# Full array rows for two small products, and six more zero products, in the opening of a scan kernel on 8 cores

**Profile.** One profiled execution on the slowest core, in us unless ns is written; L12 is line 12 of the kernel. 1 busy time (PEld: TensorE's weight loads), 2 busy tenths in 40 slices (PEclk: granted clock), 3 DMA queues, 4 the chain that ended last, 5 costly groups with the idle time before them and its releaser, 6 DMA issues.

```text
span 150.2 us, 2754 instructions; the slowest of 8 cores (147.4 to 150.2 us)
## 1 busy us (share of the span) xinstructions
PE 109.8 (73%) x538; PEld 70.6 (47%) x540; DVE 126.8 (84%) x302; ACT 99.3 (66%) x232; POOL 87.9 (59%) x86
## 2 busy tenths in 40 slices
PE   5599999999560039143955786578999999999960
PEld 1244333333110012113844765466458778879950
DVE  2456988988999999999899879998999989487872
ACT  3025858657999986999998997739048862432350
POOL 4304603399999999794997996999633000021043
PEclk9999999999996555555699689999999999999998
DMA  3740002999993895479100007793000000000002
GB/s 76 142 162 0 2 0 29 149 336 297 286 406 137 234 359 247 170 202 343 38 0 0 2 0 63 61 105 58 4 2 0 0 0 4 2 0 0 7 0 70
DMA packets 7260, 15.00 MB, mean 100 GB/s; under 512 B 534, under 2 KB 5270, under 8 KB 6220
## 3 DMA queue, kind: packets, MB, share of 16 engines
q1 hardware_dynamic: 7244, 14.83, 36.8%
HBM read 14.47 MB, written 0.36 MB: 99 GB/s over the span
## 4 chain that ended last, share of the span: by engine, by line
PE 47%; ACT 23%; issue 12%; DVE 11%; DMA 2%; ACTq 1%; POOL 1%; DVEq 0%; POOLq 0%; SPq 0%
PE HT L1044 9%; PE G L1056 7%; DVE hs L1305 5%; PE HT L879 5%; ACT Y L748 4%; PE Y L846 4%; PE HT L856 3%; ACT HT L734 3%; PE HT L911 2%; DMA gates<-tap_line 2%; PE CB L1056 2%; PE G L846 2%; DVE hc L1326 2%; ACT CB L748 2%; ACT G L748 2%
## 5 line engine op out<-in xcount | busy, mean ns | idle before, releaser
L562 POOL TENSOR_TENSOR db<-dtu,b_bc 128x1024 f32<-128x1024 f32 x9 | 21.2, 2377 | 1.7 <-DMA b_bc<-b_rows 1.7
L846 PE MATMUL Y<-fw,hc 128*128 128x128 f32 x128 | 20.9, 300 | 0.0
L846 PEld LDWEIGHTS Y<-fw,hc 128*128 128x128 f32 x128 | 17.4, 158 | 2.6 <-issue 1.3
L596 POOL TENSOR_TENSOR db<-dtu,b_bc 128x768 f32<-128x768 f32 x9 | 16.6, 1855 | 1.3 <-DVE dtu L1250 1.3
L1044 PE MATMUL HT<-xn1T,w_sb 128*128 128x384 f32 (+1 forms) x64 | 16.5, 383 | 0.3 <-ACT xn1T L771 0.3
L734 ACT ACTIVATE early<-dt,rw 128x128 f32<-128x128 f32 (+1 forms) x40 | 16.0, 466 | 0.0
L800 ACT ACTIVATE hT<-HT 128x384 f32<-128x384 f32 x16 | 7.8, 490 | 9.8 <-PE HT L1044 9.8
L1305 DVE TENSOR_TENSOR_SCAN hs<-HT,db 128x770 f32<-128x770 f32 x8 | 14.0, 1751 | 0.3 <-issue 0.3
L1305 DVE TENSOR_TENSOR_SCAN hs<-early,G 128x770 f32<-128x770 f32 x7 | 12.3, 1750 | 2.2 <-ACT db_last L829 1.5
L1056 PE MATMUL G<-w_sb,hT 128*128 128x128 f32 x96 | 12.8, 278 | 0.0
L502 POOL TENSOR_TENSOR rs_r<-rs_r,neg_half 128x3 f32<-128x3 f32 (+1 forms) x2 | 1.4, 708 | 18.3 <-DVE rs_r L1100 18.3
(11 more groups left out here) (221 smaller groups left out, 279.3 us busy)
## 6 DMA issues: line engine op xcount, KB each, us to landing
b_bc<-b_rows SPq DMA_DIRECT2D x6, 1024.0 KB, 9.3
w_sb<-w SPq DMA_DIRECT2D x2, 1024.0 KB, 18.7
b_bc<-b_rows SPq DMA_DIRECT2D x2, 512.0 KB, 6.8
b_bc<-b_rows SPq DMA_DIRECT2D x3, 256.0 KB, 5.3
trow<-c_rows SPq DMA_DIRECT2D x4, 192.0 KB, 7.7
rw<-rest_w SPq DMA_DIRECT2D x1, 513.5 KB, 6.5
dtu<-c_rows SPq DMA_DIRECT2D x1, 512.0 KB, 11.6
u_own<-c_rows SPq DMA_DIRECT2D x1, 512.0 KB, 15.1
```

What stands on the lines that cost most here:

```text
L562: last = gp.tensor_tensor(halves(big(db, s)), halves(dtu[BEFORE][:, :]), b_bc[:, s * T:(s + 1) * T].unsqueeze(1).to_broadcast([P, H, T]), ...
L596: gp.tensor_tensor(halves(flat_db(n))[:, :, 1:], of_sub(dtu[OWN], j), part(b_bc[:, s * T:(s + 1) * T], j).unsqueeze(1).to_broadcast([P, H, ...
L846: return mm(dst, src, first("ident"), start=start, stop=stop, is_transpose=True)
```

**Starting point.**

| | before |
|---|---|
| device time, median of 3 executions | 152.5 us |
| the profiled execution's own time | 152.18 us |
| span of its slowest core (core 4) | 150.2 us |
| spans of its 8 cores | 147.4 to 150.2 us |
| mean granted TensorE clock, by core | 0.849 to 0.893 |
| TensorE busy on core 4 | 109.8 us (73%) |
| VectorE busy on core 4 | 126.8 us (84%) |
| ScalarE, GpSimd busy on core 4 | 99.3 us (66%), 87.9 us (59%) |

**Reference program.**

```python
xn = x * rsqrt(mean(x**2) + eps) * norm_scale
u, z = split(xn @ in_proj_w + in_proj_b)                 # 256 channels each
u = silu(causal_conv1d(u, conv_kernel) + conv_bias)      # 4 taps
dt = (u @ dt_in_w + dt_in_b) @ dt_out_w + dt_out_b + dt_bias   # rank 64 -> 256 channels
dt = clip(softplus(dt), 0.001, 0.1)
b, c = tanh(u @ b_proj_w + b_proj_b), tanh(u @ c_proj_w + c_proj_b)   # 16 states each
# scan over tokens: h[d, s] = exp(dt[d] * a[d, s]) * h[d, s] + dt[d] * u[d] * b[s]
y = sum_s(h[d, s] * c[s]) + u * d_skip
x = x + layernorm(attn(layernorm(x))); x = x + layernorm(moe(layernorm(x)))
```

**Patch.** The zeroed rows 64 to 127 of `dtr` and rows 0 to 63 of `bcT[BEFORE]` let two products use all 128 array rows: the step-size product (its weights already have zeros in rows 64 to 127) and the spread of state 0's B row (the column of the identity that picks row 64 is used whole). The results are the same. Four zero products are added to the six in front, and two behind the transpose of the own tokens.

```diff
--- before.py
+++ after.py
@@ -517,6 +517,7 @@
             gp.memset(c3[0:B_AT, :], 0.0)
             gp.memset(neg_half[:, :], -0.5)
             gp.memset(bcT[OWN][0:rank, :], 0.0)
+            gp.memset(bcT[BEFORE][0:rank, :], 0.0)
             gp.memset(act_const[:, 0:1], o1)
             gp.memset(act_const[:, 1:2], o2)
             gp.memset(u_plain[:, T:T + HALO], 0.0)
@@ -894,17 +895,18 @@
             def spread_b_first():
                 pe.wait_ge(bc_taken, 1)
                 pe.wait_ge(rank_taken, 1)
-                mm(GB[:, :], first("ident", B_AT, 1)[B_AT:B_AT + states, :].to_broadcast([states, P]), bcT[BEFORE][B_AT:B_AT + states, :],
+                mm(GB[:, :], first("ident", B_AT, 1).to_broadcast([P, P]), bcT[BEFORE][:, :],
                    start=True, stop=True).then_inc(b_first, 1)
 
             def project_dt(c):
                 pe.wait_ge(rank_taken, c + 1)
+                pe.wait_ge(ones_ready, 1)
                 for h in range(H):
-                    mm(half(GU[c], h), rest("w_dt", h * P, P)[0:rank, :], dtr[0:rank, :],
+                    mm(half(GU[c], h), rest("w_dt", h * P, P), dtr[:, :],
                        start=True, stop=True).then_inc(dtx_done, 1)
 
             pe.wait_ge(warm_ready, 1)
-            keep_clock(6, half(Y, 1))
+            keep_clock(10, half(Y, 1))
             pe.wait_ge(line_loaded, 16)
             pe.wait_ge(ones_ready, 1)
             for k in range(0, taps * inner, T):
@@ -916,6 +918,7 @@
             project_u(BEFORE, 1)
             keep_clock(2, half(Y, 1))
             transpose_x(OWN)
+            keep_clock(2, half(Y, 1))
             project_rcb(BEFORE)
             keep_clock(5, half(Y, 1))
             project_dt(BEFORE)
@@ -1180,6 +1183,7 @@
                                                first("nscale"), first("win", 0, inner), ALU.mult, ALU.mult)
 
             ve.memset(tap_row, 0.0).then_inc(row_cleared, 1)
+            ve.memset(dtr[rank:P, :], 0.0)
             ve.memset(tap_ones, 1.0).then_inc(ones_ready, 1)
             stats_x(BEFORE)
             dve.wait_ge(rows_loaded, 16)
```

**Forecast.** The prediction took the slowest core to set the time, with its opening bound mostly by TensorE's order of products. Cores 4 and 7 would gain, leaving others at 149.0 us slowest: 152.2 - 1.2 = 151.0 us, range 149.6 to 152.5.

**After the run.** New time over old: 0.990, so faster.

The changed kernel takes 150.64 us (median of 5 executions, 150.61 to 151.17) against 152.09 us of the kernel before: a ratio of 0.990, with a 95% interval of 0.9874 to 0.9927. The profiled execution took 150.64 us itself, with a span of 149.0 us on its slowest core. In the experiments, medians and counts leave out the executions in which a whole die was slow.

A forecast was written before the change was run, and what follows sets the result against it.

The forecast's parts named there:

- the opening's loss reaches the end: Opening, up to about 34 us: the chain of waits runs mostly through TensorE, and what it loses reaches the core's end.
- The front: Core 4's tap products: four more zero products fill the 1.75 us stop, clock rises sooner, 1.8 us less, some 1.5 us left.
- The price on cores with an early line: Where the tap line lands early, extra zero products push the tap products back, some 0.4 us beyond what VectorE's wait hides.
- the half-empty array: Core 7, eight records behind the 64-row and 16-row products: few rows bring a short clock fall; 128 rows save 1.7 us.
- The wider products cost nothing, as their columns stay: Step-size product and spread: using 128 array rows adds no time, because the number of columns is unchanged.
- The two products behind the transpose cost about 0.15 us: Zero products behind the transpose of the own tokens: a loss of about 0.15 us set against the gains.
- The sum: Whole kernel: cores 4 and 7 fall to about 148.7 us, others at 149.0 us gain less; 1.2 us less in all.
- The strongest way to slower: Clock rises no sooner, low-row products not the fall's cause: zero products delay core 7 about 1 us net, 153.3 us.

**Why the prediction was right, and where it missed.**

The prediction said 151.0 us, with 149.6 to 152.5 us as its range; the kernel took 150.64 us, 1.0% less than before.

**The main cause, shown.** The kernel ends with its slowest core, and a core of the kernel before could be late in two separate ways, both with TensorE's clock at half speed in the first 28 us. First, the line of tap weights lands at a moment that differs by core; where it was late, TensorE stood idle behind its six zero products and the tap products ran at half speed (3.75 us, in place of 1.9 us). Second, on some cores the clock fell while TensorE was fully busy, right behind the products with 64 and 16 array rows, and the next eight records took 5.40 us in place of 3.70 us (one product is recorded as two). Four more zero products alone removed the first and gave a ratio of 0.9947 (0.9914 to 0.9981); full rows alone removed the second and gave 0.9952 (0.9922 to 0.9982); both, 0.990. 0.9947 x 0.9952 = 0.9899, so within these intervals the two add up. With one half alone the slowest cores of the profiled execution were those that the other cause made late: the two whose clock fell (149.7 and 150.5 us), or the two with a late line (150.4 and 150.2 us). Cores at 149.5 us or more were 75 of 208 before, 15 of 88 and 29 of 96 with one half, 1 of 40 with both.

**That the opening's loss reaches the end** was right. From VectorE's first weighting product on, seven of the eight cores before need 120.3 to 121.0 us, whether they enter at 27.0 or at 29.7 us. The core whose clock fell loses its time behind that point: it needs 122.7 us.

**The front: right in place, a little small in size.** The prediction saw 1.8 us at the tap products of the core with the late line, of which 1.5 us would be left behind a wait for VectorE. Of two cores with a line at 6.4 to 6.5 us, the one with six zero products started its first u product at 11.50 us and the one with ten at 9.69 us: all of the 1.8 us was left. The latest core now enters the work on the states at 27.71 us, 2.0 us sooner, and with the four products alone at 27.70 us. With only two zero products in front the tap products took 3.42 to 3.75 us on all 8 cores. The Trainium skill, in "TensorE: Matmul & The Clock Gate", section "What's actually happening", says that the throttled state is the default and activity releases it; the trace agrees: with a line that lands at 6.4 to 6.5 us the tap products took 3.75 us behind six zero products and 1.95 us behind ten. The price on cores with an early line was also near: 0.4 us was forecast; with the four products alone the first u product starts at 9.47 to 9.91 us, and at 9.25 to 9.56 us on the four cores of before with the earliest lines.

**The clock's fall: right about its removal, too coarse about its cause.** The prediction blamed "the half-empty array". In the profiled executions it came between 22 and 24 us on 4 of 24 cores that had both narrow products (3.0 us from their start to the next), on none of 48 cores with one of them or none, and on 5 of 8 when the five zero products ahead had few rows too (4.2 us). That the rows are the cause is shown most plainly by two kernels that differ in nothing but the rows of these two products: both have 16 rows in the five zero products ahead; with the two products narrow the clock fell on 5 of 8 cores, with both at 128 rows on none. That one narrow product is too little is likely, not shown: none of 16 profiled cores fell with only one, where 4 of 24 did with both, and over the timed executions 4 of 112 cores came to 149.5 us or more with ten zero products in front and one narrow product, against 15 of 88 with the same front and both. Later, behind the own tokens' step-size product, 64 rows in that product alone, after a wait of 1.69 us for its input on the core looked at, went with a fall on 6 of 8 cores, so a rule by the length of the stretch doesn't hold everywhere. Why some cores escape is open.

**"The wider products cost nothing, as their columns stay": right for the sum, but not the whole of it.** They take no longer than before (1.95 us with 128 rows and 1.98 us with 64 for the step-size product), and the product behind them starts 0.31 us sooner on every core, which the prediction didn't see. Little of it reaches the end. From the start of the step-size product, VectorE's first weighting product comes after 7.59 us in place of 7.68 us. And the end of the core comes after 128.4 us on average (32 profiled cores with 128 rows in both products), against 128.5 us on the 23 with both narrow whose clock didn't fall; the standard error of each mean is under 0.1 us. The cores whose clock fell there need 130.1 to 132.0 us. So what the full rows are worth is the fall that doesn't come, about 2 us on a core that has it. TensorE's weight loads on core 7 before, then after (columns of a timeline; the bracket is the idle time of the weight load's side):

```profile
21.42 0.29 PEld L897 LDWEIGHTS G<-bcT,fw 16*128 16x128 f32 x2 [0.76 <-issue]
22.47 0.34 PEld L879 LDWEIGHTS HT<-xnT,zs 128*128 128x128 f32 x2 [0.76 <-issue]
```

```profile
21.44 0.19 PEld L898 LDWEIGHTS G<-bcT,fw 128*128 128x128 f32 x1 [0.24 <-issue]
21.87 0.19 PEld L880 LDWEIGHTS HT<-xnT,zs 128*128 128x128 f32 x1 [0.24 <-issue]
```

Before, the load of the next product waits 0.76 us where the number of rows changes, and starts with its product (22.47 us both). After, it starts at 21.87 us, 0.43 us ahead of its product at 22.30 us, under the one still running. With the spread alone back at 16 rows, two changes of the row count, the stretch was 2.94 us; with the step-size product alone back at 64 rows, one change within the stretch, 2.84 us; against 2.65 us.

**"The two products behind the transpose cost about 0.15 us"** was wrong in a small way: they cost nothing that shows, as they fill 0.5 us of waiting for VectorE, and without them the kernel took 150.60 us (ratio 0.9858, 0.9814 to 0.9901, an interval that overlaps that of the change). They gain nothing that shows either.

**The sum** was 1.2 us and the measured gain 1.45 us; the interval of the ratio spans 1.1 to 1.9 us, so the difference isn't clear of the noise. The front gained 0.3 us more than forecast and 0.15 us weren't paid; both point the way of the difference, but no run puts it down to either. One residue is open: the slowest core after, 149.0 us, entered early (27.24 us) but needed 121.8 us from there; what it lost later wasn't tried.

**The strongest way to slower** (the clock rises no sooner, and the low-row products aren't the cause of its fall, 153.3 us) was refuted in both halves: tap products of 1.95 us behind a late line, and no fall at 22 to 24 us on any of 32 cores with full rows in both products.

**What to carry to other kernels.**

Where the slowest of several cores is timed, compare the cores of one trace at the same instruction: a delay that only some of them show (a late DMA, a clock that falls on one core in eight) sets the time. Where there are two such causes, removing one leaves the cores that the other makes late: here each alone gave 0.5% and both gave 1.0%. TensorE products with few rows, in a stretch that TensorE holds up, are worth widening with cleared rows: no cost of it showed here, and it took away a fall of the clock worth 2 us on the core that had it. Fill idle time of TensorE in front of its first needed products up to the latest moment at which their data may land, not the usual one, and weigh that against the cores whose data lands early (about 0.4 us later here). Two fill products where TensorE waited 0.5 us for another engine gained nothing.

**What the runs showed that was not expected.**

- TensorE's clock can fall with TensorE fully busy: with 16 rows in the five zero products too, 4.2 us of products with few rows in all, it went from 1.00 (19 to 22 us) to 0.50 (24 to 26 us) on one core with no idle time.
- At the start the recorded clock and the products disagree. On core 4 of the kernel before the records grant 1.00 while the tap products ran at half speed, so the rise is read from durations:

```profile
6.20:9.70 3.50, 3.50 (x4) 1.00 0.80 245
```

- A fall at 39 to 42 us, behind the own tokens' step-size product, came on 6 of 8 cores with 64 rows in the step-size products and 128 in the spread, and on none of the 40 profiled cores that gave it 128; no cost of it showed (150.67 us).
- Each change of the row count from one product to the next delayed the next by 0.15 to 0.2 us: the stretch of 2.65 us became 2.84 us with one change in it, and 2.94 and 2.96 us with two.
- Two cores of the change's profiled execution (0 and 1) show a granted clock that is neither level. Core 0, then core 2 of the same die:

```profile
32.00:36.00 4.00, 3.96 (x11) 0.81 1.01 276
36.00:42.00 6.00, 4.83 (x9) 0.81 1.01 307
```

```profile
32.00:36.00 4.00, 3.07 (x11) 1.00 1.00 276
36.00:42.00 6.00, 3.86 (x8) 1.00 0.96 316
```

  The four records of `project_rcb` for the own tokens took 2.27 us on core 0 and 1.88 us on core 2. The Trainium skill, in "TensorE: Matmul & The Clock Gate", section "Seeing it yourself", tells of a peak-current limiter that takes a whole die to 13/16 of the clock. The 0.81 agrees with 13/16; that it is the whole die does not agree with this trace, where two of the die's four cores stay at 1.00.
